# Columns streamed by the pair products of a gated linear attention, on one core

## The edit

The matmul of step t streams the 28 columns of its own step. Before, it streamed up to 96 columns, as far as the bank's used part went: its own 28 and those of the next two or three steps, whose results the next steps overwrite. The number of matmuls and their weights stay as they are, and so does what is left in PSUM at the end.

```diff
-FILL_A = 96
...
                             for side in (0, 1):
                                 m, col = 2 * mp + side, (mp * CAP + t) * QH
-                                n = min(FILL_A, (CAP - t) * QH)
+                                n = QH
                                 e = m * MCOLS + at + (t - steps[0]) * wide
                                 last = mm(PS[u][side * SLOT:side * SLOT + wide, 3, col:col + n], U[u][:, e:e + wide],
                                           qMh[u][:, (m * CAP + t) * QH:(m * CAP + t) * QH + n], start=True, stop=True, skip_group_check=True)
...
                     for t in steps:
-                        n = min(FILL_A, (S - t) * QH)
+                        n = QH
                         last = mm(PS[u][:wide, 0, t * QH:t * QH + n], U[u][:, at + (t - steps[0]) * wide:at + (t - steps[0] + 1) * wide],
                                   qSh[u][:, t * QH:t * QH + n], start=True, stop=True)
```

## The program it belongs to

```python
def _gla(q, k, v, gk):
    def step(Smat, inp):
        qt, kt, vt, gt = inp
        Smat = Smat * jnp.exp(gt)[..., None] + kt[..., None] * vt[..., None, :]
        o = jnp.einsum('...k,...kv->...v', qt, Smat)
        return (Smat, o)
...
    o_mem = jnp.moveaxis(_gla(to_t(q), to_t(k), to_t(v), to_t(gk)), 0, 2)
    o_rout = _reconstruct(o_mem, trunc, sorted_idx, rw, mask, b, s0)
...
    o_sh = jnp.moveaxis(_gla(tt(qs), tt(ks), tt(vs), tt(gks)), 0, 1)
    o = o_rout + o_sh
```

## Baseline

| | |
|---|---|
| time, median of 3 runs | 1004.52 us |
| the profiled execution's own time | 996.94 us |
| its span | 995.1 us |
| PE (matmul) busy | 846.9 us, 85% |
| PEld (weight load) busy | 591.1 us, 59% |
| DVE, ACT, POOL busy | 528.3, 368.5, 187.0 us |
| granted TensorE clock, mean | 0.908 |
| pair products of the memories (L646), busy | 16.3 + 16.2 us, 720 records |
| pair products of the shared one (L657), busy | 16.3 + 16.3 us, 340 records |

### Profiler output for the unedited kernel

One profiled execution on the slowest core, in us unless ns is written; L12 is line 12 of the kernel. 1 busy time (PEld: TensorE's weight loads), 2 busy tenths in 40 slices (PEclk: granted clock), 3 DMA queues, 4 the chain that ended last, 5 costly groups with the idle time before them and its releaser, 6 DMA issues. The chain is left out here.

```text
span 995.1 us, 17079 instructions
## 1 busy us (share of the span) xinstructions
PE 846.9 (85%) x6160; PEld 591.1 (59%) x6161; DVE 528.3 (53%) x1543; ACT 368.5 (37%) x1014; POOL 187.0 (19%) x227
## 2 busy tenths in 40 slices
PE   5688989879889879889879999799675679999991
PEld 4557748648657657567567577465352346666660
DVE  1347475555675665664664665645535234444444
ACT  1324515315335144145145154142122335555550
POOL 2001312202203013012113022022130700000044
PEclk8789998998999989889989889887796889999996
DMA  9600000010000000000100000000545511111133
GB/s 372 243 16 2 2 6 2 1 37 1 2 6 2 20 18 1 6 1 1 36 2 2 6 2 1 5 2 6 206 175 165 201 45 46 42 42 53 42 103 119
DMA packets 25225, 50.75 MB, mean 51 GB/s; under 512 B 4678, under 2 KB 21164, under 8 KB 23612
## 3 DMA queue, kind: packets, MB, share of 16 engines
q1 hardware_dynamic: 19724, 39.39, 11.2%
q0 software_dynamic: 3840, 4.49, 1.7%
q10 hardware_dynamic: 1584, 5.83, 1.6%
HBM read 37.64 MB, written 12.03 MB: 50 GB/s over the span
## 5 line engine op out<-in xcount | busy, mean ns | idle before, releaser
L1358 PE MATMUL ps<-arena,xsT 128*128 (+1 forms) x264 | 126.7, 604 | 0.2 <-DVE xsT L1519 0.2
L408 PE MATMUL ps<-arena,xT 128*119 128x256 f32 (+4 forms) x360 | 96.2, 394 | 26.7 <-ACT xT L715 15.8
L891 POOL TENSOR_TENSOR rstd<-ve,roots 119x1 f32<-119x1 f32 (+1 forms) x60 | 34.6, 576 | 295.2 <-DVE ve L965 295.2
L408 PEld LDWEIGHTS ps<-arena,xT 128*119 128x119 f32 (+1 forms) x360 | 60.0, 208 | 50.4 <-ACT xT L715 16.3
L524 PE MATMUL ps<-arena,xT 128*119 128x512 f32 (+1 forms) x160 | 89.9, 702 | 0.0
L715 ACT ACTIVATE xT<-ps 128x238 f32<-128x238 f32 x70 | 25.9, 370 | 136.5 <-PE ps L399 136.5
L1358 PEld LDWEIGHTS ps<-arena,xsT 128*128 128x128 f32 x264 | 48.8, 195 | 36.1 <-issue 34.5
L1373 PE MATMUL ps<-arena,hmT 128*128 (+1 forms) x264 | 62.5, 379 | 0.7 <-ACT hmT L1440 0.7
L1373 PEld LDWEIGHTS ps<-arena,hmT 128*128 128x128 f32 x264 | 50.1, 190 | 21.6 <-issue 15.6
L1489 POOL DMA_INDIRECT token_rows<-expert_out,posu x20 | 22.6, 1130 | 163.2 <-DMA expert_out<-y 157.4
L1045 DVE TENSOR_REDUCE mxh<-ps 119x4 f32<-119x476 f32 (+1 forms) x80 | 43.9, 598 | 17.0 <-issue 9.1
(11 more groups left out here) (295 smaller groups left out, 1725.3 us busy)
## 6 DMA issues: line engine op xcount, KB each, us to landing
arena<-in_experts SPq DMA_DIRECT2D x6, 1536.0 KB, 14.7
arena<-in_experts ACTq DMA_DIRECT2D x3, 1536.0 KB, 15.9
arena<-in_l SPq DMA_DIRECT2D x1, 3882.0 KB, 27.6
arena<-in_patches SPq DMA_DIRECT2D x10, 357.0 KB, 3.2
expert_rows<-zeros SPq DMA_DIRECT2D x24, 128.0 KB, 4.7
xs<-expert_rows SPq DMA_DIRECT2D x24, 128.0 KB, 2.1
expert_out<-y SPq DMA_DIRECT2D x24, 128.0 KB, 1.7
arena<-in_l SPq DMA_DIRECT2D x1, 2789.0 KB, 13.0
```

Of the source, the lines that this page charges most:

```text
L408: last = mm(PS[u][:tk, bank, lo:lo + n], xT[u][:, c * TOK:c * TOK + tk], w[:, c * n:(c + 1) * n], start=(c == 0), stop=(c == KC - 1))
L891: G.tensor_tensor(rstd[u][:tk, :], ve[u][:tk, :], roots[:tk, 0:1], ALU.pow).then_inc(rstd_ready[half], 1)
L1358: last = mm(PS[u][:, 1 + p, :], xsT[u][:, c * 128:(c + 1) * 128], view(arena[:], e_at + (p * KC + c) * FF, [1, FF]), start=(c == 0), stop= ...
```

## A guess before measuring

The prediction took TensorE to set the pace at the pair products. Half of 20 us saved, 10 us, against 19 us of new clock drops made it 9 us slower: 1013 us, range 990 to 1036 us.

## Timing with the edit

New time over old: 0.9897, so faster.

The changed kernel took 994.34 us, median of 4 runs (992.84 to 995.56), against 1004.59 us of the kernel before in the same session (1001.69 to 1007.53): a ratio of 0.9897 (95% interval 0.9865 to 0.9929), 10.3 us faster.

What follows compares the result with a forecast made beforehand.

Steps and rivals of the forecast that it cites:

- The other side that the forecast named: Clock falls where it fell before and half the saving reaches the end: 994 us; faster by over 0.3% had chance 0.33.
- The saving of the pair products: Memories' and shared steps' matmuls, paced by weight loads at 0.88 ns a column: at most 2.0 us a group, 20 us.
- Halving that saving for waits: Behind the pair products TensorE soon waits for other engines, so only half the 20 us counts: 10 us.
- The price of the clock: Behind the pair products, one more clock drop in seven of ten groups, 2.7 us each: 19 us slower.
- the streamed columns hold up the clock: Fill keeps TensorE streaming through 6 us just ahead of waits; without it the engine mostly loads weights there.
- The account by the saving less the clock's price: Experiments' theory A: gain is TensorE time out of the pair products; the low clock behind them takes part back.

Runs made afterwards that it cites:

- the larger one: Changed kernel run again ten times against the kernel before nineteen times, no edit: 994.58 against 1000.56 us, ratio 0.9922 (0.9880 to 0.9963).

## Review

### Why the prediction was wrong

The forecast was 1013 us, slower; the kernel took 994.34 us. The other side that the forecast named, 994 us, is the number that came, but by luck: it had half of the saving lost in waits and no new low clock, and the runs show neither.

**The main cause.** The change takes about 1.92 us of TensorE time out of the pair products (the two rows of matmuls in the diff, the memories' and the shared steps') of each of the first nine groups (6.16 to 4.24 us in the group at 389 us), 17 us in all, and no longer waiting takes it back: over eight groups TensorE idled 57.1 us before and 56.7 us after. The granted clock takes part of it back: right behind the narrow pair products it now falls to 1.2 GHz in eight of the ten groups, and in the last one while they still run. What is left is 10.3 us by the first comparison and 6.0 us by the larger one (1000.56 to 994.58 us). That the clock is what takes it back is shown by a kernel that streams 56 columns for the memories and 28, 56, 84 or 112 for the shared steps: its pair products take 4.64 us, nearly as little, the clock stays at 2.4 GHz behind them, and it took 975.7 us where the changed kernel beside it took 994.6.

**The saving of the pair products was nearly right.** The forecast scaled weight loads from other rows and had 2.0 us a group, 1.94 us left for the memories and 2.24 for the shared steps; measured are 1.92, with 1.84 and 2.40 us left. The shared steps' miss is mostly in their 63-column weights, at 68.9 ns a record where the scaling gave 56. In the tenth group nothing was saved (7.11 us before, 7.13 after). The memories' 72 records go by at 1.84 us / 72 = 25.6 ns on average: 22.5 and 21.8 ns with weights of 21 and 42 columns, and 28.8 to 36.9 ns with 63. The Trainium skill, in "TensorE: Matmul & The Clock Gate", section "Wait — 56ns, not 53.3ns?", has a floor of about 25 ns from start to start however few columns are streamed; the average lies at it, but the records with 21 and 42 columns go below it, and here the measurement decides.

**Halving that saving for waits was the first wrong step.** The forecast saw TensorE half idle behind this stretch and took half of the saving to be lost there. Over eight groups the idle time did not grow (57.1 and 56.7 us), so the waits moved forward with TensorE. Much of what they are for is made from TensorE's own results: the copies by ScalarE that TensorE waited 15.8 us for had themselves waited 95.4 us for its transposes. One wait did eat a saving, in the last group, where it grew from 0.87 to 1.47 us: VectorE's product that it is for came no sooner.

**The price of the clock was the second.** The drop itself was foreseen, and in about as many groups: eight, with a ninth inside the last group's pair products, and not seven. But each was charged at 2.7 us, on top of old drops (the stretches at half clock that come behind waits) that stay as they are: 19 us. Measured, the new drop in the group at 389 us cost 1.64 us (the clock was 0.67 for 5 us, and the untouched products with v and transposes took that much longer), and the old ones got shorter. In that group the drop at 408 us ended at 412.2 and not at 415.4 us, the one at 432 us at 436.1 and not at 439.3 us, and the group took 68.0 us (389.67 to 457.70) and not 71.3 (389.52 to 460.81). In the group behind it they did not, and there the low clock ate the saving almost wholly (72.2 to 71.9 us). Over eight groups seven new drops added 23.9 us of low time and the old ones gave back 13.6 (81.9 to 68.3 us). The low time so rose to 92.2 us, which costs 5 us, and the pair products gave 8 x 1.92 = 15.4 us: 10.2 us by this sum, 9.6 us by the trace. Behind the eight groups, where the clock was 0.68 and not 0.78, the changed kernel lost 5.0 us although it saved 0.7 there. Put right from these two profiled executions, the sum is 17 us saved, 5 us charged over eight groups and about 6 us behind them: 6 us faster (an estimate). With the clock's price alone put right the forecast would have been 1004.5 + 11 - 10 = 1005.5 us, and with the waits alone 1004.5 + 19 - 20 = 1003.5 us; with both it is 995.5 us, or 998.5 with the 17 us that were really saved.

**What the fill was worth.** That the streamed columns hold up the clock was right, and they hold it up by much: against the kernel with 56 and up to 112 columns, most of which fit behind the weight loads, the narrow one loses 18.8 us. What was overlooked is that the fill of 96 columns cost more than it had to. With 28 columns for the memories and up to 96 for the shared steps, as before, the kernel took 980.5 us; with it the other way round, 991.8 us. With the shared steps wide no low clock followed right behind the pair products; with the memories wide it did so in the last two groups alone.

**Rivals.** That the gain came only from the later drops getting shorter because a new one came first, with the pair products' own saving eaten, would have put the kernel with 56 and up to 112 columns at 996 us or more; it took 975.7 us, and its old drops got shorter with no new one ahead of them. The account by the saving less the clock's price, as it stood before these runs, was too small as well: it allowed that kernel 984 us at best, and 992 us for narrow memories alone, where 980.5 us came. All the kernels with fewer columns have less low time away from the pair products than the one before (68.3, 64.9, 58.0 and 71.7 against 81.9 us in eight groups). Why the drops behind the waits get rarer or shorter when TensorE is quicker was not settled; their time is in the account, their cause isn't.

**What is not closed.** The profiled executions differ by 2.9 us, the medians by 10.3 and 6.0. The kernel before varies with its clock (995.82 us at a mean of 0.913, 1010.38 us at 0.894, in nineteen runs), and its profiled run is among the quick ones; the runs of the changed kernel lie within 6 us. The median of the nineteen ran at 0.902, which by its span makes 196 us of low time against 184 in the profiled run; where in the kernel those further 12 us lie no trace shows.

### What to carry to other kernels

Before taking out columns that look useless, find what sets the pace of the matmul beside them: columns that stream while the next weights load are free (here the shared steps took 2.42 us with up to 112 columns and 2.40 with 28), and only those beyond that cost time. Price a clock drop by the sum of low time over whole rounds of the loop, not by the one drop that is new, and count a wait as eating a gain only if the thing waited for doesn't move with it.

### What the runs showed of the hardware

The granted clock fell, 1.3 us behind it, after a stretch in which the records show TensorE busy without a gap (4.24 us of pair products, 28 columns to a weight load), and did not fall behind the same matmuls with 56 and up to 112 columns. The Trainium skill, in "TensorE: Matmul & The Clock Gate", section "HAM oscillation — how this bites in real kernels", ties such drops to idle gaps of TensorE. The drops at 408 and 432 us do stand behind waits (TensorE busy for 2.88 of 5.61 us and 6.18 of 9.00 us ahead of them in the kernel before); the one behind the pair products, at a busy time of 4.24 of 4.24 us, doesn't, and here the measurement decides.

The two sides of the memories' products, which write to different halves of the partitions, went by at 28.8 to 36.9 ns a record with 63-column weights and 28 columns streamed, where the shared steps, which have one side, took 68.9 ns with as many. That the loads of the two sides overlap is the likely reason; no run had one side alone.
